# A chunked state-space scan: the product within the chunk cut into halves of 64 tokens, and the router logits moved into the projection

**Trace summary.** The page is one execution under the profiler, slowest core; times in us unless marked ns, Lnnn a source line. Parts: engine busy times, 40 slices in busy tenths (PEclk is TensorE's granted clock), DMA queues, the critical chain, the costliest instruction groups (busy, mean ns, idle before and its releaser), DMA issues. The chain is left out here.

```text
span 1676.4 us, 26249 instructions
## 1 busy us (share of the span) xinstructions
PE 1580.9 (94%) x9448; PEld 1372.8 (82%) x9448; DVE 1178.7 (70%) x2680; ACT 787.5 (47%) x1613; POOL 567.6 (34%) x474
## 2 busy tenths in 40 slices
PE   6999989999999999999988999998889999999997
PEld 4689878989988888758877888887778788888896
DVE  6777688777677657665976777777567936766663
ACT  3333333455465254335367777776321314454542
POOL 2100020000001023401546677766300024777764
PEclk9999999999999999999988999999799999999999
DMA  7000000000110000312044232222141125565653
GB/s 232 5 1 1 2 1 26 1 26 1 51 51 26 14 7 20 113 35 85 32 130 151 77 87 82 79 72 66 53 152 51 51 72 169 137 169 144 145 122 38
DMA packets 83224, 116.36 MB, mean 69 GB/s; under 512 B 17773, under 2 KB 62361, under 8 KB 82201
## 3 DMA queue, kind: packets, MB, share of 16 engines
q1 hardware_dynamic: 69144, 96.21, 17.8%
q0 software_dynamic: 12288, 17.31, 5.8%
q10 hardware_dynamic: 1664, 1.18, 0.2%
HBM read 86.37 MB, written 27.68 MB: 68 GB/s over the span
## 5 line engine op out<-in xcount | busy, mean ns | idle before, releaser
L2922 POOL DMA_INDIRECT out<-k_eo,idx x64 | 116.9, 1827 | 73.2 <-DVE k_eo L3016 58.9
L2126 POOL DMA_INDIRECT k_xe<-rows_dram,idx x64 | 81.4, 1272 | 175.8 <-DVE idx L3486 140.4
L1954 PE MATMUL d_pO<-d_sp,d_raw 128*128 128x257 f32 x512 | 114.5, 380 | 3.3 <-DVE x L1334 3.2
L1954 PEld LDWEIGHTS d_pO<-d_sp,d_raw 128*128 128x128 f32 x512 | 95.6, 189 | 17.5 <-DVE x L1334 3.9
L584 ACT ACTIVATE b_p<-b_pS,b_nmax 128x384 f32<-128x384 f32 (+16 forms) x32 | 38.1, 1190 | 128.3 <-DVE b_nmax L726 128.3
L62 PE MATMUL b_pO<-b_vh,b_ph 128*128 128x256 f32 x302 | 87.8, 291 | 5.1 <-DVE b_pl L707 5.1
L64 PE MATMUL b_pO<-b_vl,b_ph 128*128 128x256 f32 x302 | 85.3, 283 | 0.0
L63 PE MATMUL b_pO<-b_vh,b_pl 128*128 128x256 f32 x302 | 85.3, 283 | 0.0
L2794 PE MATMUL g_py<-g_wide,g_dlm 128*128 128x64 f32 x512 | 67.8, 289 | 18.3 <-ACT h_ex L2384 17.2
L2794 PEld LDWEIGHTS g_py<-g_wide,g_dlm 128*128 128x128 f32 x512 | 64.2, 204 | 25.1 <-issue 24.2
L2368 ACT ACTIVATE g_dlm<-d_cumb,mod 128x128 f32<-128x128 f32 x256 | 79.5, 439 | 0.9 <-DMA d_cumb<-cum_dram 0.9
(11 more groups left out here) (591 smaller groups left out, 5444.6 us busy)
## 6 DMA issues: line engine op xcount, KB each, us to landing
d_cumb<-cum_dram SPq DMA_DIRECT2D x32, 512.0 KB, 4.4
k_wf<-in_WgT SPq DMA_DIRECT2D x16, 512.0 KB
k_wf<-in_WuT SPq DMA_DIRECT2D x16, 512.0 KB
k_wf<-in_WdT SPq DMA_DIRECT2D x16, 512.0 KB
rows_dram<-h_hx SPq DMA_DIRECT2D x32, 136.0 KB, 3.9
x<-in_x SPq DMA_DIRECT2D x8, 512.0 KB, 10.3
d_w<-in_w SPq DMA_DIRECT2D x4, 1024.0 KB, 6.2
uT_dram<-d_ug SPq DMA_DIRECT2D x16, 256.0 KB, 2.4
```

The source lines that it names most:

```text
L1954: last = nc.tensor.matmul(pO[:, t % 2, 0:PW], raw[e][:, t * P:(t + 1) * P], proc[e], start=e == 0, stop=e == E - 1)
L2126: nc.gpsimd.indirect_dma_start(out=m.xe[:, e % 2, t, :], out_offset=None, in_=m.rows, in_offset=bass.IndirectOffsetOnAxis(ap=column(m, e, ...
L2922: nc.gpsimd.indirect_dma_start(out=out, out_offset=bass.IndirectOffsetOnAxis(ap=column(m, e, t), axis=0), in_=eo[:, e % 2, t, :], in_offse ...
```

**Old kernel.**

- kernel before, median of 3: 1668.15 us
- the profiled execution: its own time; its span: 1678.23 us; 1676.4 us
- busy over the span: TensorE, VectorE, ScalarE, GpSimd: 94%, 70%, 47%, 34%
- the scan, 862 to 1216 us of the span: busy TensorE, VectorE, ScalarE, GpSimd: 324.31, 260.62, 241.05, 229.48 of 354 us
- 940 to 1020 us, TensorE busy at granted clock 1.00: 75.92 of 80 us
- scan, TensorE's `within` waiting for ScalarE's exponential of the logits: 17.2 us in 25 waits
- scan, VectorE's sums waiting for GpSimd: 25.4 us in 27 waits
- scan, ScalarE's scores waiting for VectorE's reciprocal: 88.5 us in 29 waits

**Computes.**

```python
def _mamba2(u, W_in, b_in, A_log, D_skip, dt_bias, W_out, b_out):
    zxbcdt = u @ W_in + b_in                 # z, xs (8 heads x 64), Bm, Cm (64), dt (8)
    dt = softplus(zxbcdt[..., -HEADS:] + dt_bias)
    decay = exp(dt * -exp(A_log)); dtx = dt[..., None] * xs
    def step(h, inp):
        dec_t, dtx_t, B_t, C_t = inp
        h = dec_t[:, :, None, None] * h + dtx_t[..., None] * B_t[:, None, None, :]
        return h, einsum('bhpn,bn->bhp', h, C_t)
    y = scan(step) + D_skip[None, None, :, None] * xs
    return (y.reshape(B, L, INNER) * silu(z)) @ W_out + b_out
# behind it, with h = layernorm(x) * (1 + cb) + sb:
logits = einsum('bsd,ed->bse', h, gate_w)    # 16 experts
scores = softmax(logits, axis=-1).transpose(0, 2, 1)
```

**Change tried.** Three edits. The product within the chunk is made of two products per head, each with 64 columns of the weights, so that each writes 64 partitions of the output; it stands in front of the two products of `states`, which have this shape already. The router logits of job n - 4 are computed inside the projection of job n + 1, behind its first slab, where they came behind the whole projection. On ScalarE the exponential of the logits comes before the evacuation of the projection; on VectorE the shares and the smallest logit come before `weigh`.

```diff
 # ScalarE, per job
                 if is_job(n - 5):
                     scores(n - 5)
+                if is_job(n - 4):
+                    weights(n - 4)
                 if is_job(n + 1):
                     evacuate(n + 1)
-                if is_job(n - 4):
-                    weights(n - 4)
 # VectorE, per job
                 if is_job(n - 2):
                     variance(n - 2)
+                if is_job(n - 5):
+                    shares(n - 5)
+                if is_job(n - 4):
+                    least_logit(n - 4)
                 if is_job(n):
                     weigh(n)
...
-                if is_job(n - 5):
-                    shares(n - 5)
-                if is_job(n - 4):
-                    least_logit(n - 4)
                 if is_job(n - 3):
                     normalise(n - 3)
 # TensorE, project(n), for i in (2, 1, 0)
                     if i == 1:
                         pe.wait_ge(s["pz_set"], n)
                         if n == 1:
                             correlate(0)
+                        if is_job(n - 5):
+                            logits(n - 5)
 # TensorE, within(n)
                 for h in range(HEADS):
-                    last = nc.tensor.matmul(py[:, h * HD:(h + 1) * HD], mt[:, h, :], dtx[:, b, h * HD:(h + 1) * HD],
-                                            start=True, stop=True)
+                    for half in HALVES:
+                        last = nc.tensor.matmul(py[half.rows, h * HD:(h + 1) * HD], mt[:, h, half.rows], dtx[:, b, h * HD:(h + 1) * HD],
+                                                start=True, stop=True)
 # TensorE, per job
-                if is_job(n - 4):
+                if is_job(n - 4) and not is_job(n + 1):
                     logits(n - 4)
```

**Estimate beforehand.** The prediction took TensorE to bound the scan at 9.98 us a job. Jobs of 9.4 to 9.6 us would give back 11 to 16 us over 30 jobs: 1668.15 minus 14 is 1654 us, range 1643 to 1669.

**Effect.** Change in run time: -1.2%.

The kernel with the change takes 1647.97 us (median of 4 runs, 1645.71 to 1650.99) against 1668.05 us for the kernel before (4 runs, 1666.12 to 1671.93). The ratio is 0.9878, with a 95% interval of 0.9853 to 0.9903: faster by 20.1 us.

What follows compares the result with a forecast made beforehand.

Steps and rivals of the forecast that it cites:

- The sum behind it: Over the scan: each job falls from 9.98 to 9.4 to 9.6 us; 30 jobs give back 11 to 16 us.
- The wait of TensorE for the exponential of the logits goes: Before the product within the chunk: earlier logits and exponential remove TensorE's 0.44 us idle time, about 0.4 us a job.
- The halved product costs 1.0 to 1.9 us, with its halves side by side: Product within the chunk: 16 passes in 1.90 us become 32 narrower, overlapping ones costing 1.0 to 1.9 us.
- Not all of that comes out, since a ring closes: Projection end, ScalarE's evacuation through turned-row copy, logits, two thirds of the projection: about 9.45 us limits a job.
- A job of before takes 9.98 us: In the scan before the change: one of 32 jobs, between successive products within the chunk, takes 9.98 us.
- my own ends of 9.4 and 9.6 us: Scan job length forecast after the change: 9.4 to 9.6 us, down from 9.98.
- The way to be slower: Halved product: non-overlapping passes, each with about 0.09 us fixed start, take 2.9 us; kernel 1684 us; chance of slower 0.16.

Runs made afterwards that it cites:

- one more move: Kernel after with the turned-row copy ahead of the decay exponential, plus the turn of scores by expert moved into the next job's projection: 1634.27 us, ratio 0.978.

**Why the prediction was right, and what it left out.**

The time that I forecast, 1654 us in a range of 1643 to 1669, holds the measured 1648 us, and faster was right. The sum behind it, some 30 equal jobs that each lose about half a microsecond, is less than the whole story, and that the time came so close is in part luck. A job is one chunk of 128 tokens in the scan's loop.

- **The main cause was not in the sum.** The larger part of the 20.1 us lies in a few late jobs, and one move takes the three longest of them away: VectorE's shares (the reciprocal of the sum of the exponentials, and the scores made with it) in front of the weighing of the decay matrix. With this move alone the kernel took 1655.2 us against 1669.6 us for the kernel before beside it, 14.5 us, or 9 to 16 by the 95% interval. ScalarE needs the reciprocal for its scores, and the scores stand in front of the evacuation of the projection. In three late jobs of the profiled execution of before, an extra operation of 1.2 us on VectorE delayed the reciprocal. In the first of them ScalarE waited 3.35 us for it and the evacuation started 1.20 us after the end of the projection in place of 0.19; in each of the three TensorE stood idle for 1.37 us, and its granted clock then fell from 1.00 to 0.50. They took 14.15 to 14.43 us where the steady ones took 10.2. The row of that wait stood among the numbers of before, 88.5 us in 29 waits, and the prediction gave it no term. Even in a steady job the move was worth 0.16 us (10.19 to 10.03).
- **It is not the only way to lose those three jobs.** The halved product alone, without the move, brought them to 10.44, 10.09 and 11.65 us, and both together gave no more than the halving alone (1639.2 and 1640.7 us). With the logits one slab later than in the change, putting the shares and the smallest logit back behind the weighing made the kernel faster (1651.5 to 1642.5 us), and its three jobs with extra work, 11.37, 9.83 and 9.87 us, kept the full clock. The finished change with the shares alone put back was not run, so what they give inside it is not shown. Without the halving the rest of the change still gave 16.9 us (1652.2 against 1669.2 us).
- **The wait of TensorE for the exponential of the logits goes.** Right: after the change nothing in TensorE's list of waits names it. I took it as about 0.4 us a job from one pair of jobs; it had been 0.44 us in one steady job and mostly 0.72 to 0.93 us in the next.
- **The halved product costs 1.0 to 1.9 us, with its halves side by side.** Right, at the good end: 0.98 us against 1.90. With the loops exchanged, so that products on the same partitions follow each other, the same 32 passes took 1.70 us and the kernel 1656.1 us against 1640.7.
- **Not all of that comes out, since a ring closes.** A ring is a chain of work over several engines that must be gone round once for each job. I said that the moved logits close one, and this is right in mechanism. From the end of a projection, ScalarE starts 0.20 us later and ends the copy of the turned rows 6.85 us after that; then 0.10 us to the logits, 0.44 for them, 2.17 for the two slabs: 9.76 us, and nearly every job has exactly this length. I had said 9.45 us; the terms that I gave too small were the logits (0.36), the slabs (2.09), the hand-over between engines and the 0.04 us of the copy. Moving the copy ahead of one exponential made every second job 8.83 us. Putting the exponential of the logits back into the ring made all of them 10.03 us.
- **A job of before takes 9.98 us.** Too short: this was one pair of jobs. Eighteen of them take 10.19 us on average, so that both ends of my difference were low by 0.2 to 0.3 us and the difference, 0.43 us a job, came out as said (0.4 to 0.6): two errors that cancelled. On 18 jobs that is 7.65 us, on 30 it would be 13, and by my own ends of 9.4 and 9.6 us it would have been 11 to 17 and not 11 to 16. A part of it, 0.16 us, is the shares' as well.
- **What the halving is worth depends on what else sets the job.** I gave the 0.92 us and said that part of it would be lost; nearly all was. Taken out of the finished change it moves a steady job by 0.03 us and the kernel by 4.3 us (1652.2), 3.5 of them in the last job of the scan (14.48 against 11.02 us in the profiles). Alone on the kernel before it gives 27 to 28 us (1640.7 us), more than the whole change, and its steady jobs take 9.31 us on average. That the logits behind the whole projection close no such ring is my reading of this; what fits it is that opening the ring of the finished change, by the moved copy, brings the steady jobs to the same 9.30 us.
- **The way to be slower**, passes that don't overlap at 0.09 us each, did not occur; even one at a time they took 0.053 us.

How much of a long job is idle time and how much is clock can be estimated from its row: a mean granted clock of 0.76 over 14.15 us is some 3.4 us, and the longer stop is 0.6 to 0.9 us, together what the job takes more than a steady one. What stays open is how many such jobs an ordinary execution has. The profiled one of before was 10 us slower than the median, and the mean granted clock differs between runs of one kernel (before: 1665.8 us at 0.985, 1680.2 at 0.976). Of the runs with a mean of 0.985, those of before took 1664.8 to 1668.6 us and the one of after 1651.0, so a faster kernel remains at an equal mean clock.

**What to carry to other kernels.**

When an operation is moved into a loop that several engines share, write down the ring that it closes and add up its length: here moving the logits made a ring of 9.76 us and hid almost all of a saving of 0.92 us, and one copy moved in front of an exponential took that ring apart in every second job (1639.2 us, and 1634.3 us with one more move, the best of the study). A wait on an engine that is not the bottleneck should be judged by what stands behind it in that engine's order, and by how late it ends; neither its sum nor its length tells. ScalarE waited 3.35 us where TensorE then lost 1.37 us and the clock, and 4.28 us in an ordinary job of 10.11 us, where the evacuation still started 0.19 us after the projection. And where a change has several parts, time the parts alone; here one third of the diff beat the whole.

**What the hardware showed.**

- f32 products with 64 columns of weights whose outputs lie in the two halves of the partitions run side by side if they alternate: 32 passes in 0.98 us, against 1.70 us in the order half by half and 1.90 us for the 16 full ones. The Trainium skill, TensorEngine Tiling (Array Packing), section Overview, gives up to 2 times for a small dimension of 64 and less. By that rule, the trace agrees, with 1.94 times: the narrow side here is the right-hand one (dtx, 64 columns a head), while the weights had 128 columns and were cut in two.
- Around the halved products the weight loads stand idle in two places: 0.17 us in front of the halved product, as here in the kernel after, where no such record stands in front of the full one (the change without the halving); and 0.39 us behind the state-making pair, which has 64 columns of weights too, in the kernels before and after alike. Between the halved product and the pair there is no idle record. But between the full product and the pair, in the kernel before, there is none either (1002.38 to 1002.45 us), so that not every change of shape shows one.

```profile
996.60 1.01 PEld L2797 LDWEIGHTS g_py<-g_wide,g_dlm 128*64 128x64 f32 x32 [0.17 <-issue]
...
998.11 0.20 PEld L2814 LDWEIGHTS g_pip<-ident,h_hx 128*128 128x128 f32 x2 [0.39 <-issue]
```

- The Trainium skill, TensorEngine Tiling (Array Packing), section Key Properties, says that a change of tiling mode drains TensorE. The two idle times above would fit that; the full product in front of the pair does not show it, and no run here tests it.
- In the profile of before, a stop of TensorE of 1.37 us in an otherwise dense stretch came four times, once early in the scan (a job of 12.92 us, mean granted clock 0.87) and in the three late jobs, and each time a stretch at the level of 1.2 GHz followed it. With the halving alone it came four times as well: two of them were followed by such a stretch (jobs of 12.32 and 11.65 us, means 0.86 and 0.85) and two by none (10.44 and 10.09 us, clock 1.00). A stop of 0.84 us in every job, in the kernel with the exponential behind the evacuation, had no fall of the clock after it from job 5 to job 29. What tips it was not found.
